# Writing the negated row maxima of an attention stage into the score operand without a trip through DRAM

## The diff under test

Before, two transfers store the turned maxima of a batch (64 partitions of 32 fp16 values each) to a DRAM tensor; the loads of pair n+2 are issued; then the queue waits for the stores, and one transfer brings 8 KB back as one row. After, four transfers (32 partitions each) go from the turned tile straight to the row, as pieces of 32 fp16 values. TensorE waits for a count of 64 a pair in place of 16, and VectorE's wait ahead of the next turn is on these transfers in place of the stores.

```diff
@@ -157,7 +157,6 @@
-        m_dram = nc.dram_tensor("maxima", (2, 2, CH, 2, CH), F16, kind="Internal").ap()
@@ -239,7 +238,7 @@
-        m_out = sem2("m_out"); m_in = sem2("m_in"); scattered = sem("scattered")
+        m_in = sem2("m_in"); scattered = sem("scattered")
@@ -394,14 +393,13 @@
                     if within(n, -1, PAIRS - 1):
                         sp.wait_ge(mt_done, 2 * (n + 1) + b_ + 1)
                         for s in range(2):
-                            sp.dma_start(m_dram[b_, s].rearrange("r a q -> a r q"), mxt[KQ * s:KQ * s + KQ, b_, :]).then_inc(m_out[b_], 16)
+                            row = qt[w][b_][D_ROWS:D_ROWS + 1, HP * s:HP * s + HP].rearrange("p h (c a q) -> p a (h c) q", a=2, q=CH)
+                            for a_ in range(2):
+                                r = KQ * s + CH * a_
+                                sp.dma_start(row[:, a_], mxt[r:r + CH, b_, :]).then_inc(m_in[b_], 16)
                     if within(n, 0, PAIRS - 2):
                         hold(sp, s_ps, 3 * (STEPS * n + 2 * b_ + 2), seen_sp)
                         load_heads(n + 2, u, b_)
-                    if within(n, -1, PAIRS - 1):
-                        sp.wait_ge(m_out[b_], 32 * (n + 2))
-                        rows = m_dram[b_].rearrange("s (h c) a q -> (s h) (c a q)", c=NKQ)
-                        sp.dma_start(qt[w][b_][D_ROWS:D_ROWS + 1], rows[None]).then_inc(m_in[b_], 16)
@@ -575,7 +573,7 @@
-                            pe.wait_ge(m_in[b_], 16 * (n + 1))
+                            pe.wait_ge(m_in[b_], 64 * (n + 1))
@@ -955,7 +953,7 @@
-                        need(dve, m_out[b_], 16 * (n + 1))
+                        need(dve, m_in[b_], 64 * (n + 1))
                         nc.vector.transpose(mxt[:, b_, :], mx16[:, b_, :]).then_inc(mt_done, 1)
```

## The computation

```python
x = L0_attn_x                                # (32, 256, 128) float32
xn = _layernorm(x)
# attention: 16 heads of width 8, rope on q and k
att = einsum('bhtd,bhsd->bhts', q, k) / sqrt(8)
att = softmax(where(causal, att, -inf))
y = einsum('bhts,bhsd->bhtd', att, v) @ Wproj.T + bproj
# mixture: 8 experts, 2 of them for each token, 64 places for each expert in each of 8 groups
out = x + y + ffn(xn, w_router, wi, wo)
```

## Baseline

| what | value |
|---|---|
| time, median of 3 runs | 535.42 us (535.37 to 537.43) |
| the profiled execution: its own time | 534.91 us |
| the profiled execution: span of the core | 533.0 us |
| TensorE busy | 448.4 us (84%) |
| VectorE busy | 380.7 us (71%) |
| ScalarE busy | 287.2 us (54%) |
| GpSimd busy | 292.4 us (55%) |
| mean granted TensorE clock | 0.964 |
| chain that ended last | TensorE 59%, VectorE 17%, ScalarE 11%, issue 8%, DMA 2% |
| stretch 230 to 440 us | TensorE busy 183.16, VectorE 171.35, ScalarE 122.55, GpSimd 126.55 us; DMA share 0.31 |

### Profiler output for the unedited kernel

The page is one execution under the profiler, slowest core; times in us unless marked ns, Lnnn a source line. Parts: engine busy times, 40 slices in busy tenths (PEclk is TensorE's granted clock), DMA queues, the critical chain, the costliest instruction groups (busy, mean ns, idle before and its releaser), DMA issues.

```text
span 533.0 us, 24785 instructions
## 1 busy us (share of the span) xinstructions
PE 448.4 (84%) x10406; PEld 339.3 (64%) x10406; DVE 380.7 (71%) x805; ACT 287.2 (54%) x464; POOL 292.4 (55%) x290
## 2 busy tenths in 40 slices
PE   2999999858887888988888888898898887899980
PEld 2445544457675777767777777777777776477770
DVE  5898787778996788888788888888878873221220
ACT  3577777423646556555655655656555566533410
POOL 1488888920000078765756755755755700068885
PEclk9999999955998999999999999999999999999995
DMA  4267868850223123333143243143233214357643
GB/s 138 74 178 221 221 193 226 221 153 4 55 55 84 36 73 75 86 81 89 43 120 76 56 105 95 36 117 82 56 91 94 53 45 127 115 125 136 116 55 30
DMA packets 81936, 53.80 MB, mean 101 GB/s; under 512 B 12301, under 2 KB 78431, under 8 KB 80240
## 3 DMA queue, kind: packets, MB, share of 16 engines
q1 hardware_dynamic: 72848, 47.98, 34.1%
q0 software_dynamic: 8704, 4.32, 6.0%
q10 hardware_dynamic: 288, 0.03, 0.0%
HBM read 28.80 MB, written 29.95 MB: 110 GB/s over the span
## 4 chain that ended last, share of the span: by engine, by line
PE 59%; DVE 17%; ACT 11%; issue 8%; DMA 2%; POOL 1%; POOLq 1%; ACTq 0%; DVEq 0%
PE PS L562 14%; DVE mx L951 11%; ACT shared L723 6%; PE PS L540 6%; PE PS L511 6%; PE PS L536 5%; PE PS L477 5%; PE PS L531 5%; PE PS L637 4%; PE PS L514 4%; PE PS L591 4%; PE PS L461 3%; ACT xd L665 3%; PE PS L472 2%; DVE y_r L937 1%
## 5 line engine op out<-in xcount | busy, mean ns | idle before, releaser
L951 DVE TENSOR_REDUCE mx<-PS 128x4 f32<-128x1024 f32 (+3 forms) x224 | 199.6, 905 | 36.1 <-PE PS L514 35.6
L1079 POOL DMA_INDIRECT slot_rows<-xd x128 | 125.1, 978 | 41.2 <-issue 41.2
L536 PE MATMUL PS<-qt,kt 128*64 128x64 f16 x2048 | 110.7, 196 | 33.0 <-ACT shared L723 28.2
L723 ACT ACTIVATE shared<-PS 128x1024 f32<-128x1024 f32 x64 | 65.5, 1024 | 108.0 <-PE PS L540 108.0
L511 PE MATMUL PS<-kt,qt 65*64 65x64 f16 (+2 forms) x1536 | 101.0, 228 | 17.7 <-DVE mx L951 15.2
L536 PEld LDWEIGHTS PS<-qt,kt 128*64 128x64 f16 x2048 | 89.9, 111 | 40.5 <-issue 29.1
L514 PE MATMUL PS<-kt,qt 128*64 128x64 f16 x2048 | 108.0, 199 | 0.3 <-issue 0.3
L540 PE MATMUL PS<-qt,kt 65*64 65x192 f16 (+2 forms) x1536 | 102.5, 223 | 0.2 <-issue 0.2
L511 PEld LDWEIGHTS PS<-kt,qt 65*64 65x64 f16 x1536 | 77.1, 113 | 31.0 <-DVE mx L951 24.4
L1027 POOL TENSOR_TENSOR shared<-shared,b_all 128x512 f32<-128x512 f32 x16 | 20.3, 1267 | 128.6 <-DMA shared<-x 128.5
L514 PEld LDWEIGHTS PS<-kt,qt 128*64 128x64 f16 x2048 | 88.2, 114 | 3.3 <-issue 0.5
(11 more groups left out here) (98 smaller groups left out, 563.3 us busy)
## 6 DMA issues: line engine op xcount, KB each, us to landing
qk_parts<-parts SPq DMA_DIRECT2D x32, 256.0 KB, 2.6
kt<-qk_parts SPq DMA_DIRECT2D x32, 192.0 KB
qt<-qk_parts SPq DMA_DIRECT2D x32, 192.0 KB
x_in<-x SPq DMA_DIRECT2D x16, 256.0 KB, 3.1
qk_parts<-parts SPq DMA_DIRECT2D x32, 128.0 KB, 2.6
shared<-x SPq DMA_DIRECT2D x16, 256.0 KB, 4.1
out<-shared SPq DMA_DIRECT2D x16, 256.0 KB, 4.5
slot_rows<-slot_fill SPq DMA_DIRECT2D x16, 132.0 KB, 3.1
```

Of the source, the lines that this page charges most:

```text
L536: ins = nc.tensor.matmul(dst[KQ * s:KQ * s + KQ, 0:KQ], columns(kt[u][b_], P, s, pr, c, c + 1), columns(qt[u][b_], P, s, pr, c, c + 1), st ...
L723: nc.scalar.activation(pe_t[q][:, 3 * UNIT:5 * UNIT], bank(0, 2), ACT.Exp, scale=SCALE).then_inc(p_exp, 1)
L951: nc.vector.reduce_max(mx[:, b_, pairs[0]:pairs[-1] + 1, chunk], view[:, :, 0:KQ * (chunk + 1)], AX).then_inc(mx_done, 1)
L1079: nc.gpsimd.indirect_dma_start(slot_dram, bass.IndirectOffsetOnAxis(ap=xd_i[:, t, ROW + c:ROW + c + 1], axis=0), xd[:, t, 0:ROW], None, bo ...
```

## A guess before measuring

The prediction took the attention stage to be bound by the loop of TensorE, ScalarE and VectorE. Its terms summed to 0 on the path, giving 535.3 us, 533.6 to 537.1 with 8 chances in 10.

## Timing with the edit

New time over old: 1.0108, so slower.

The changed kernel takes 541.24 us (median of 20 runs, 536.85 to 547.41), the kernel before 535.14 us (20 runs, 533.48 to 540.15). The ratio is 1.0108, with a 95% interval of 1.0091 to 1.0125. The profiled execution of the changed kernel took 537.27 us with a span of 535.5 us, and is one of the shorter ones.

What follows compares the result with a forecast made beforehand.

Steps and rivals of the forecast that it cites:

- nobody waited for the row of maxima: At a batch's first scores, TensorE follows ScalarE's exponential; the row would land 1.1 us earlier, where nobody waits for it.
- the estimated 4.3: At a batch's first scores before the change: row there at 330.7, TensorE starting at 334.95, 4.3 us to spare.
- The way to slower that the prediction named: 64-byte pieces landing late; at 10.4 us, 1 us lost at each of 32 waits, 567 us; slower by over 0.5%: 0.07.
- the size of the issue: On the queue: four transfers take at most 2.1 us in place of 1.06 plus 0.23, from 0.53 us per 64-partition store.
- The head loads, said to be issued up to 1.1 us later: On the queue: head loads issued up to 1.1 us later, absorbed, as pair n+2 needs them about one sweep later.
- the sum on the path is 0: Attention stage: earlier row, later head loads and VectorE's new wait add 0 to the path; within 0.5% had chance 0.87.
- that queue idle for 217.6 us: The sync engine's queue idles 217.6 us for the maxima, so it absorbs the longer issue.

## Review

### Why the prediction was wrong

The prediction was 535.3 us, with 0.87 for no change; the kernel took 541.24 us in place of 535.14, a ratio of 1.0108.

**Right: nobody waited for the row of maxima.** It was said that the row lands some 4 us ahead of TensorE's first scores, so an earlier landing buys nothing. In the changed kernel the row landed on average 5.0 us ahead (3.9 before, by the landings in both traces; in the batch that the prediction read, 3.0 us and not the estimated 4.3), TensorE's start still followed ScalarE's exponential by 0.14 us, and nothing was gained. The way to slower that the prediction named, pieces that land after TensorE wants the row, did not happen either.

**Wrong: the size of the issue.** The four issues were put at 2.1 us at most, from the 0.53 us of a 64-partition store, as an upper bound. They took 2.4 to 3.5 us, with a median of 0.59 us for one and up to 1.78. The head loads, said to be issued up to 1.1 us later, were issued 2.2 us later and landed 2.1 us ahead of their use in place of 4.3. This error is not shown to have cost anything.

**Wrong: "the sum on the path is 0", as if the queue had only to absorb its own issue time.** This is the step that failed: the four small transfers were put at nothing, and the kernel with them took 6.1 us more. The prediction priced the transfers as waits of the sync engine's queue and found that queue idle for 217.6 us. The cost does not come as a wait for the row, nor, as far as was measured, through the queue's lateness: with the head loads delayed as much by idle transfers in the kernel before, the time was 537.0 us, ratio 1.0020 (0.9989 to 1.0052), and with the load of the residual delayed it was 536.85 us, ratio 0.9997.

**The main cause: each batch's maxima leave in four small transfers where there were two.** (Each ratio here is to the kernel before on the same chip, where that took 535.1 to 537.7 us.) With the two stores of the kernel before split into four, the maxima still going through DRAM, the kernel took 538.6 us, ratio 1.0063 (1.0025 to 1.0102). With four transfers to DRAM and no load back it took 541.17 us, ratio 1.0061 (1.0028 to 1.0093); with four into an SBUF tile that nobody reads, 542.2 us, ratio 1.0070 (1.0032 to 1.0107). So the split gives 0.25 to 1.0% of the 1.1%, 0.6 in the middle. In all eight comparisons with four transfers, six of them with transfers into SBUF, the kernel was slower than the one before, with ratios from 1.0061 to 1.0121 and every interval above 1; in the two that kept the two stores and only issued loads later it was not shown to be (1.0020 and 0.9997). The two kernels without the load back and with the unread tile have a row of zeros in the operand and another scale in the exponentials, so their inputs are other values than in the real one.

**How the four transfers cost it is not settled.** The time of the queue is not shown to be it: eight idle loads take the queue 2.4 us a batch, the split stores 0.7 to 1.4 us more than the two, and the idle loads gave 1.0020 (0.9989 to 1.0052), an interval that just overlaps that of the split. Nor is it the number of DMA engines, at least on the direct route: transfers of 31 partitions, which raise the semaphore in 2 updates in place of 16, still had 1.0108 (1.0030 to 1.0186, 4 executions). In the split stores the number of transfers and these updates (16 a store in place of 3) changed together, and no run takes them apart there.

**The other 0.4 to 0.5% is not settled either.** It would go with the direct route as a whole. The clearest mark of that route is that TensorE's announcements of finished matmuls (the rise of a semaphore) come late, 31 of 450 by over 0.3 us against 3 of 453 before, and 36, 30 and 9 where the pieces went to the operand in 31-partition transfers, to a spare SBUF tile, and to DRAM. In the changed kernel TensorE also waited longer for ScalarE's exponentials from 190 to 440 us. These two lines of the waits, kernel before and then the changed kernel, show it (total us, times, longest us):

```profile
PE PS L536 <- ACT shared L723: 22.2, 29, 0.9
```

```profile
PE PS L534 <- ACT shared L721: 28.9, 41, 0.9
```

But the kernels with 30 and with 9 late announcements took the same time, and with 31-partition transfers, as slow as the changed kernel, that wait was 21.8 us. So neither the late announcements nor this wait is shown to set the time. And the intervals of the split stores (1.0025 to 1.0102) and of the change (1.0091 to 1.0125) overlap a little, so the remainder itself is not beyond doubt.

**TensorE's clock goes with a part of the loss.** Some profiled executions have short stretches at its lower level in the stage. In a second profile of the changed kernel (540.54 us) the granted clock was 0.83 from 150 to 160 us where the kernel before has 1.00, and that part of the stage took 2.6 us longer; direct transfers of 31 partitions without that stretch took 0.5 us longer there, and the kernel before with later head loads, which had it, 2.5 us longer. Seven later batches with such a stretch, in five profiles, took 11.8 to 12.6 us, where a batch of the kernel before takes 10.2 on average. But the mean granted clock does not tell the kernels apart: on one chip it was 0.9565 over the executions of the changed kernel and 0.9601 over those of the kernel before, but also 0.9563 over those of the kernel before with a later load of the residual, where no time was lost. Whether lost time brings the lower level or the lower level the lost time, these runs do not tell.

**A theory that looked good and fell.** VectorE's 6.4 us of extra busy time come for 5.3 us (32 x 0.165) from the scaling of the maxima, which waits for GpSimd's addition. Taking that addition away left every scaling at 0.18 us and the kernel at 543.67 us. The changed kernel's loss is not there.

### What to carry to other kernels

A trip through DRAM that nobody waits for cost nothing here (four stores to DRAM gave 1.0063 with the load back and 1.0061 without it), and taking it out was not free, as it raised the number of transfers: two of 64 partitions became four of 32, and each of the four took 0.59 us to issue where one of the two took 0.49. Idle time of a queue shows that it can take more issues, not that more transfers are free beside it; price them by a run with the split alone. And extra busy time in the profile, even with its cause in plain sight, is not yet lost time: take the cause away before believing it.

### What was not expected of the hardware

- One issue of a transfer from 32 partitions into an SBUF row took 0.59 us in the middle and up to 1.78 us; to DRAM 0.42 us, up to 1.9; one from 64 partitions to DRAM 0.49 us and 0.61 at most.
- TensorE's semaphores rose late beside transfers that write 64-byte pieces into SBUF, by 0.3 to 0.8 us mostly, also where the tile written is one that no engine reads (30 of some 440, against 9 with DRAM as the destination). The Trainium skill, SBUF — State Buffer (Who interferes with whom), has it that "DMA never contends with a compute engine". The late announcements don't sit well with that, but as matmul ends are modelled, they don't disprove it.
- The same 64-byte pieces raise the transfer's semaphore in 16 updates from 32 partitions, in 2 from 31, and in 3 from 64 partitions stored in two halves.
- A batch of some 10.2 us took 11.8 to 12.6 us when it held a short stretch at TensorE's lower level (seven batches; in one of them the granted clock was 0.83 over 10 us).
- From one execution of the same program to the next the time varied by 7 us: 536.85 to 543.94 in the changed kernel, with one more at 547.41, and 533.48 to 540.15 in the kernel before.
